# One 512-column sine product with exchanged head halves in place of two of 256 columns

**Profile.** How to read it: one execution, slowest core, us unless ns; L and a number is a source line. 1 busy time by engine, 2 the same in 40 slices (tenths; PEclk the granted TensorE clock), 3 DMA queues, 4 the chain that set the end, 5 groups by cost and what they waited for, 6 DMA issues and landing times. The chain is left out here.

```text
span 4530.6 us, 75498 instructions
## 1 busy us (share of the span) xinstructions
PE 3826.9 (84%) x25504; PEld 2465.9 (54%) x25504; DVE 2420.9 (53%) x3608; ACT 2175.5 (48%) x5937; POOL 1493.9 (33%) x1426
## 2 busy tenths in 40 slices
PE   3565789988988988988988988988988888898997
PEld 1232655555555556555556556556556556556554
DVE  6655655555545555545545545545545545555542
ACT  2223655455445555445455545445545545545542
POOL 5500433233323333323323323323324323333320
PEclk6676788989989989988989988989999999989988
DMA  8600000001000001000001000001000001000000
GB/s 285 204 9 33 1 1 1 2 1 57 1 29 1 2 1 57 1 29 1 2 1 57 6 24 2 2 1 57 19 11 2 2 16 43 29 1 1 1 1 38
DMA packets 37885, 117.37 MB, mean 26 GB/s; under 512 B 4165, under 2 KB 15745, under 8 KB 29313
## 3 DMA queue, kind: packets, MB, share of 16 engines
q1 hardware_dynamic: 37504, 112.16, 7.2%
HBM read 76.50 MB, written 35.65 MB: 25 GB/s over the span
## 5 line engine op out<-in xcount | busy, mean ns | idle before, releaser
L831 POOL TENSOR_TENSOR qk<-raw,table 128x512 f32<-128x512 f32 x384 | 553.9, 1442 | 2025.1 <-ACT raw L981 2025.1
L870 PE MATMUL pj<-wqkv,xs 128*128 128x512 f32 x3456 | 993.6, 428 | 6.1 <-POOL xs L821 6.1
L1014 ACT ACTIVATE probs<-sc,nb,rn 128x128 f32<-128x128 f32 x1536 | 680.9, 454 | 545.7 <-DVE nb L1084 545.7
L870 PEld LDWEIGHTS pj<-wqkv,xs 128*128 128x128 f32 x3456 | 654.8, 200 | 191.1 <-issue 39.9
L835 POOL TENSOR_TENSOR qk<-qk,rot_b 128x512 f32<-128x512 f32 x384 | 489.1, 1274 | 182.4 <-DVE rot_b L1068 181.7
L1081 DVE TENSOR_REDUCE mx<-sc 128x4 f32<-128x512 f32 x384 | 261.8, 682 | 510.9 <-PE sc L899 510.9
L1068 DVE TENSOR_TENSOR rot_b<-raw,table 128x256 f32<-128x256 f32 x384 | 523.1, 1362 | 0.0
L955 PE MATMUL pj<-xc,ffw 128*128 128x512 f32 (+1 forms) x1152 | 513.0, 597 | 3.7 <-DVE xc L1111 3.7
L1067 DVE TENSOR_TENSOR rot_b<-raw,table 128x256 f32<-128x256 f32 x384 | 275.3, 717 | 425.8 <-ACT raw L981 424.3
L899 PE MATMUL sc<-kT,qT 64*64 64x128 f32 x3072 | 489.0, 304 | 0.0
L906 PE MATMUL tr<-ident,probs 128*128 128x128 f32 x1536 | 285.4, 316 | 205.0 <-ACT probs L1014 204.0
(11 more groups left out here) (167 smaller groups left out, 6420.0 us busy)
## 6 DMA issues: line engine op xcount, KB each, us to landing
parts<-wqkv SPq DMA_DIRECT2D x30, 1024.0 KB, 4.9
wqkv<-parts SPq DMA_DIRECT2D x30, 1024.0 KB, 4.9
ffw<-in_Wqkv SPq DMA_DIRECT2D x36, 512.0 KB, 5.7
ffw<-in_W SPq DMA_DIRECT2D x12, 682.0 KB
ffw<-in_Wo SPq DMA_DIRECT2D x6, 1024.0 KB
ffw<-in_W SPq DMA_DIRECT2D x6, 640.0 KB
x<-in_xT SPq DMA_DIRECT2D x2, 1024.0 KB, 6.4
kept<-x SPq DMA_DIRECT2D x8, 256.0 KB, 2.1
```

The source lines that it names most:

```text
L831: pool.tensor_tensor(q3, v.raw[:, c % 2, :].rearrange("p (h d) -> p h d", h=8), bcast(cos, (P, 8, DH)), ALU.mult).then_inc(cos_ready.sem, 1)
L870: mm = pe.matmul(pj[slot][:], v.xs[:, t % 2, xp, k, :], v.wqkv[:, c, wp, k, :], start=(n == 0 and k == 0), stop=(n == 2 and k == KC - 1))
L1014: e = act.activation(v.probs[:, c % 2, n * P:(n + 1) * P], sc[:, slot, n * P:(n + 1) * P], ACT.Exp, bias=v.nb[:, c % 2, n:n + 1], scale=v. ...
```

**Timings so far.**

| what | value |
| --- | --- |
| median of 3 runs | 4534.74 us (4522.69 to 4544.06) |
| span of the profiled execution | 4530.6 us |
| PE busy (TensorE matmul) | 3826.9 us, 84% |
| DVE busy (VectorE) | 2420.9 us, 53% |
| ACT busy (ScalarE) | 2175.5 us, 48% |
| POOL busy (GpSimd) | 1493.9 us, 33% |
| mean granted TensorE clock | 0.878 of full speed |

**Task.**

```python
def rotate_half(x):
    x1, x2 = jnp.split(x, 2, -1)
    return jnp.concatenate([-x2, x1], -1)

def attn_layer(x, Wqkv, qs, ksc, Wo):
    qkv = x @ Wqkv
    q, k, v = jnp.split(qkv, 3, -1)
    ...
    q = l2norm(q) * qs
    k = l2norm(k) * ksc
    freqs, scale = rotary_tables(n)
    cos, sin = (jnp.cos(freqs), jnp.sin(freqs))
    q = q * cos * scale + rotate_half(q) * sin * scale
    inv = 1.0 / scale
    k = k * cos * inv + rotate_half(k) * sin * inv
    out = local_attention(q, k, v)
    ...
for i in range(DEPTH):
    x = attn_layer(shift_tokens(x), Wqkv[i], q_scale[i], k_scale[i], Wo[i]) + x
    x = ffn_layer(shift_tokens(x), ln_g[i], ln_b[i], W1[i], b1[i], W2[i], b2[i]) + x
```

**Patch.** The two products of a chunk, each over 8 heads by 32 columns, become one over 8 heads by 2 halves by 32 columns. Its source is described by hand: within each head it starts at column 32, and the step from the first half to the second is -32, so that the halves are read exchanged. The table, the destination and the signal after it are the same. The waits ahead of it are unchanged.

```diff
@@ -1059,13 +1059,13 @@
                 if kind == "P" and c < 4:
                     dve.wait_ge(raw_ready.sem, raw_ready.at(u, c + 1))
                     dve.wait_ge(sum_ready.sem, sum_ready.at(u, c - 1))
-                    src = v.raw[:, c % 2, :].rearrange("p (h d) -> p h d", h=8)
                     base = 2 * DH * (c % 2)
-                    sin = v.table[:, ts:ts + 1, base + DH:base + 2 * DH]
-                    dst_b = v.rot_b[:, c % 2, :].rearrange("p (h d) -> p h d", h=8)
                     hf = DH // 2
-                    dve.tensor_tensor(dst_b[:, :, 0:hf], src[:, :, hf:DH], bcast(sin[:, :, 0:hf], (P, 8, hf)), ALU.mult)
-                    dve.tensor_tensor(dst_b[:, :, hf:DH], src[:, :, 0:hf], bcast(sin[:, :, hf:DH], (P, 8, hf)), ALU.mult).then_inc(rot_ready.sem, 1)
+                    sin = v.table[:, ts:ts + 1, base + DH:base + 2 * DH].rearrange("p o (e d) -> p o e d", e=2)
+                    dst_b = v.rot_b[:, c % 2, :].rearrange("p (h e d) -> p h e d", h=8, e=2)
+                    raw = v.raw[:, c % 2, :]
+                    turned = bass.AP(raw.tensor, raw.offset + hf, [list(raw.ap[0]), [DH, 8], [-hf, 2], [1, hf]])
+                    dve.tensor_tensor(dst_b, turned, bcast(sin, (P, 8, 2, hf)), ALU.mult).then_inc(rot_ready.sem, 1)
                     dve.wait_ge(sq_ready.sem, sq_ready.at(u, c + 1))
                     if c % 2 == 0:
                         dve.wait_ge(ln_ready.sem, ln_ready.at(u - 1, c // 2 + 1))
```

**Estimate beforehand.** The prediction took TensorE, busy 84% of the span, as the bound, so only its stalls could shrink: 19 us per 700 us, 107 us at most, of which 60 us was kept, giving 4475 us, range 4415 to 4525.

**Outcome.** Change in run time: -6.3%.

| | before | after |
| --- | --- | --- |
| median, us | 4528.72 (4522.08 to 4544.06) | 4242.44 (4236.01 to 4255.76) |
| ratio, 95% interval | 1 | 0.9371 (0.9347 to 0.9396) |
| span of the profiled execution, us | 4530.6 | 4242.9 |
| PE busy / idle (span less busy), us | 3826.9 / 703.7 | 3704.1 / 538.8 |
| VectorE busy, us | 2420.9 | 2052.3 |

The kernel is 6.3% faster. Of the 287.7 us by which the span fell, 164.9 are idle time of TensorE, and 122.8 are busy time: the same number of matmuls ran in less time.

A forecast was written before the change was run, and what follows sets the result against it.

The forecast's parts named there:

- What the merged product does on VectorE and GpSimd: On VectorE, one 512-column product of 0.69 us frees it 1.17 us earlier; GpSimd's cosine product up to 0.27 us later.
- The bound on the stalls: TensorE's 16 waits in 700 us, for probabilities and output, shorten by 1.17 us each: 107 us at most over the stack.
- Taking nearly half off for other causes: Each TensorE stall has other causes behind it, so a little over half of 107 us is kept: 60 us.
- The way to a slower kernel: GpSimd late by 0.27 us in 384 chunks, half reaching TensorE, no stall shortened: 4587 us; chance of over 0.5% slower 0.08.

**Why the prediction was wrong.**

The direction and the mechanism on VectorE were right, the size was not: 4475 us was forecast, a gain of about 60 us, and the kernel took 4242.44 us, 286 us less than before. The main cause of the gain is that VectorE's queue comes free about 1.2 us earlier in each of 384 chunks. A sine product that starts while a GpSimd product or addition runs ends only behind it: so it was in the trace before with 508 of the 768 halves, and in the trace after with 125 of the 384 merged products. No sine product waited for two. The number that shows it: with a reduction of 1.21 us per chunk added to VectorE behind the merged product, the time went back to 4519.48 us, 277 of the 286 us.

**What the merged product does on VectorE and GpSimd: right.** It was put at 0.69 us and took 0.69 where nothing blocked it. VectorE was to be free 1.17 us earlier per chunk: the durations of the products fell by 1.22 us, and the time from the first start to the last end by 1.14. GpSimd's cosine product was to be held up for up to 0.27 us and grew by 0.20 us on average (1442 to 1639 ns), with the addition starting 0.29 us earlier on average, counted from ScalarE's copy of the chunk (2.54 against 2.83 us). The Trainium skill, page "SBUF — State Buffer", section "Summary: rules for kernel authors", says that of a VectorE instruction with two SBUF inputs and a GpSimd instruction that reads SBUF, the second one to issue is fully blocked until the first finishes. The traces agree: the second of the two halves took 1362 ns on average beside the full cosine product, and 431 ns when GpSimd's products were cut to 16 columns, and with that cut the merge was worth 7.4 us.

**The bound on the stalls: wrong, and the main error.** The prediction counted 16 stalls of TensorE in 700 us and gave each at most the 1.17 us of a single chunk, 107 us in all. The count was nearly right (73 waits for probabilities and 25 for the output over the span), the size of each was not. TensorE's transposes wait for ScalarE's probabilities, and these for VectorE's row maxima and biases; two or three chunks stand together in VectorE's queue ahead of them, and their delays add up. Ahead of one stall of 4.31 us stood three chunks; the time from their first sine product to the probabilities fell from 11.38 to 7.86 us, 3.5 us, and the stall went. Of the 73 waits for probabilities over the span, 24 had three chunks ahead of them and 48 had two: 168 chunks, which at the prediction's own 1.17 us make 197 us. The wait fell from 204.0 us, 2.8 us each, to 10.1. The idle time as a whole fell by 164.9 us, where the prediction held 107 us for the most.

**Taking nearly half off for other causes: too much.** The prediction kept 60 of its 107 us. The two kinds of wait that it counted, for the probabilities and for the normalised output, fell by 233.4 us in all, and 164.9 of these, 71%, remained as a fall of the idle time; the others came back as other waits, those of the transposes of queries and keys for VectorE's copies (14.8 to 58.0 us) above all. A slack, below which added time costs nothing, was not found: with a reduction of 0.67 us per chunk added to VectorE in the changed kernel, TensorE's idle time rose by 88.1 us, and with one of 1.21 us by 153.1: 58% of the rise for 56% of the length.

**The clock was not in the sum.** TensorE's busy time fell by 122.8 us with the same 25504 matmuls, as the mean granted clock rose from 0.878 to 0.916. In the stall of 4.31 us the grant fell from 2.4 to 1.2 GHz, and TensorE's work behind it, still from 2.6 to 6.6 us after its end, ran at 1.2 GHz; with the change the same place ran at 2.4 GHz. This term does not follow the idle time in proportion: with 0.67 us per chunk put back, 88% of the fall of the busy time was gone already. Why it goes so early stays open. The Trainium skill, page "TensorE: Matmul & The Clock Gate", section "Part 1: The HAM clock gate", describes such a gate with these two levels, set by how busy the array is; the traces here agree in the levels and in the order, stall first and slow work behind it.

**The way to a slower kernel did not occur.** The prediction's strongest case against itself let the lateness of GpSimd's cosine product reach TensorE, for 4587 us. GpSimd became busier, 1595.4 against 1493.9 us, but its additions started earlier, not later. That alone gave little: with 1.21 us per chunk put back on VectorE they still started 0.13 us earlier than before the change, and the gain was down to 9 us.

**Which of VectorE's receivers counts** is only partly settled. The 1.2 us added to VectorE cost the same behind the chunk's sum of squares (4520.61 us) as ahead of it (4519.48), so the early sum of the chunk itself is not the gain. How it splits between the later sums and the maxima, biases and copies of the queue was not tried.

**What to carry to other kernels.**

When a VectorE instruction with two SBUF inputs is far longer than its size asks (here 1.36 us on average for 256 columns, against 0.42 alone), look at GpSimd's timeline beside it. Here the cost came once per VectorE instruction that met a GpSimd product, and one instruction of 512 columns was better than two of 256. When a delay per item is removed, add it up over all items that stand in the in-order queue ahead of the wait, not once per wait. Where stalls of several microseconds go, look at the granted clock behind them and add what the busy time gives back, here 43% of the gain.

**What was not expected of the hardware.**

The wait for the other engine stands inside the busy time of the instruction, not in its idle time: VectorE was busy 2420.9 us in the kernel before, and 1876.0 us with the same instructions when GpSimd's cosine product and addition were cut to 16 columns. With that cut, the kernel with two halves took 4006.86 us, and the merged one 3999.49, so that the full length of these two GpSimd instructions costs 522 us in the kernel before and 243 us after the change (4242.44 - 3999.49); how much of it is waiting on VectorE and how much GpSimd's own length was not separated. Reading each head's halves exchanged, with a step of -32 columns between them, cost nothing that shows: 691 ns for 512 columns, as long as the normalisation of the output (line 1095), which also has 512 columns and no such step.

Even an instruction of four columns can be caught. These are the rows of the bias (line 1084), which has two SBUF inputs, after the change, and then in the changed kernel with GpSimd's cosine product and addition cut to 16 columns:

```profile
L1084 DVE SCALAR_TENSOR_TENSOR nb<-mx,rn 128x4 f32<-128x4 f32 x384 | 208.5, 543 | 43.2
```

```profile
L1084 DVE SCALAR_TENSOR_TENSOR nb<-mx,rn 128x4 f32<-128x4 f32 x384 | 141.6, 369 | 43.3
```
